# Layer 1 attention of a two-layer transformer block: fp32 keys and queries in place of split ones

**Profile.** The page is one execution under the profiler, slowest core; times in us unless marked ns, Lnnn a source line. Parts: engine busy times, 40 slices in busy tenths (PEclk is TensorE's granted clock), DMA queues, the critical chain, the costliest instruction groups (busy, mean ns, idle before and its releaser), DMA issues.

```text
span 436.3 us, 6823 instructions; the slowest of 8 cores (431.0 to 436.3 us)
## 1 busy us (share of the span) xinstructions
PE 342.6 (79%) x2290; PEld 302.2 (69%) x2290; DVE 341.7 (78%) x816; ACT 242.4 (56%) x459; POOL 206.3 (47%) x231
## 2 busy tenths in 40 slices
PE   0749777996999998972999993898889888663597
PEld 0626676886988887961999992677778777552375
DVE  2799897787698777647689988999999999814763
ACT  1423656864686778653475424666667766422353
POOL 3496676375364420025044323466676766713124
PEclk9956698996999999997899996889999999855579
DMA  7802012000030001020516261312443231304300
GB/s 204 282 6 68 32 49 62 35 2 0 2 143 4 2 9 40 2 96 0 194 56 234 59 236 28 96 48 99 146 146 140 63 113 59 115 0 172 116 0 6
DMA packets 8866, 34.51 MB, mean 79 GB/s; under 512 B 1472, under 2 KB 2048, under 8 KB 7424
## 3 DMA queue, kind: packets, MB, share of 16 engines
q1 hardware_dynamic: 8832, 34.08, 23.3%
HBM read 33.95 MB, written 0.07 MB: 78 GB/s over the span
## 4 chain that ended last, share of the span: by engine, by line
DVE 39%; PE 28%; issue 16%; POOL 7%; ACT 4%; DMA 3%; SPq 2%; DVEq 0%; POOLq 0%; ACTq 0%
PE PS L184 7%; PE PS L185 7%; PE PS L186 7%; DVE KN L1545 4%; PE PS L546 3%; DVE stat L1527 2%; POOL rr L1824 2%; DVE PT_lo L1296 2%; DVE KN L1273 2%; DVE MX L1372 2%; DVE W_lo L1427 2%; DMA W_raw<-in_w_groups 2%; DVE V L1188 2%; DVE QT_hi L1495 1%; DMA mu<-in_mask_up 1%
## 5 line engine op out<-in xcount | busy, mean ns | idle before, releaser
L1824 POOL TENSOR_TENSOR rr<-vv,vec 128x2 f32<-128x2 f32 (+1 forms) x44 | 36.5, 830 | 3.5
L904 ACT ACTIVATE prob<-PS,NM,RQ 128x640 f32<-128x640 f32 (+1 forms) x32 | 29.9, 935 | 11.1 <-DVE NM L1375 11.0
L1899 POOL TENSOR_TENSOR W_lo<-W_raw,W_hi 128x1024 fp32r<-128x1024 f32 x8 | 20.7, 2591 | 32.5 <-ACT W_hi L954 32.5
L1545 DVE TENSOR_SCALAR KN<-KN,mv,rr 128x128 f32<-128x128 f32 (+1 forms) x64 | 33.7, 574 | 2.4 <-POOL rr L1824 2.3
L890 ACT ACTIVATE prob<-prob,RC 128x640 f32<-128x640 f32 (+1 forms) x32 | 28.2, 881 | 13.0 <-DVE RC L1291 12.9
L1296 DVE TENSOR_TENSOR PT_lo<-PS,PT_hi 128x640 fp32r<-128x640 f32 (+1 forms) x32 | 28.4, 886 | 7.0 <-ACT PT_hi L884 6.9
L1372 DVE TENSOR_REDUCE MX<-PS 128x1 f32<-128x640 f32 (+1 forms) x32 | 28.2, 882 | 5.7 <-PE PS L537 5.6
L184 PE MATMUL PS<-KT_hi,QT_hi 128*128 128x512 f32 x80 | 29.8, 373 | 3.6 <-DVE QT_lo L1250 3.0
L546 PE MATMUL PS<-ident,prob 128*128 128x128 f32 x176 | 25.7, 283 | 7.0 <-DVE PT_lo L1296 7.0
L184 PE MATMUL PS<-PT_hi,V_hi 128*128 128x256 f32 x96 | 29.9, 312 | 1.4 <-DVE PT_lo L1296 1.3
L184 PE MATMUL PS<-W_hi,ctx_hi 128*128 128x256 f32 x96 | 29.4, 306 | 1.2 <-DVE ctx_lo L1328 1.1
(11 more groups left out here) (273 smaller groups left out, 1284.8 us busy)
## 6 DMA issues: line engine op xcount, KB each, us to landing
W_raw<-in_w_experts SPq DMA_DIRECT2D x8, 1024.0 KB, 5.1
W_raw<-in_w_groups SPq DMA_DIRECT2D x14, 512.0 KB, 6.5
W_raw<-in_w_groups SPq DMA_DIRECT2D x8, 768.0 KB, 5.7
W_raw<-in_w_groups SPq DMA_DIRECT2D x3, 1024.0 KB, 6.2
W_raw<-in_w_experts SPq DMA_DIRECT2D x5, 608.0 KB, 5.6
W_raw<-in_w_groups SPq DMA_DIRECT2D x8, 256.0 KB, 5.7
XS<-in_w_experts SPq DMA_DIRECT2D x2, 608.0 KB, 4.2
V<-in_w_experts SPq DMA_DIRECT2D x1, 608.0 KB, 5.3
```

Of the source, the lines that this page charges most:

```text
L904: nc.scalar.activation(probs[t][:, 0:w], PS[:, base:base + w], ACT.Exp, bias=NM[:, u % 4, 0:1], scale=RQ[:, col:col + 1], accum_out=SM[:, ...
L1545: last = nc.vector.tensor_scalar(kn[:, m, :], raw[:, m, :], mv[0:rows_, n % 2, m, 0:1], rr[0:rows_, n % 2, m:m + 1], ALU.subtract, ALU.mult)
L1824: nc.gpsimd.tensor_tensor(root, vv[0:rows_, n % 2, 0:blocks], minus_half[0:rows_, :].broadcast_to([rows_, blocks]), ALU.pow).then_inc(L["r ...
```

**Starting point.**

| what | value |
|---|---|
| time, median of 3 runs | 438.92 us (438.76 to 459.29) |
| profiled execution, span of its slowest core (core 4) | 436.3 us |
| spans of the eight cores in it | 431.0 to 436.3 us |
| PE busy | 342.6 us, 79% |
| DVE busy | 341.7 us, 78% |
| ACT busy | 242.4 us, 56% |
| POOL busy | 206.3 us, 47% |
| 320 to 340 us: DVE, PE, POOL, ACT busy | 19.05, 17.61, 14.82, 13.37 us |

**Task.**

```python
ln_out = _ln(x)
q  = _ln(fp8_linear(ln_out, wq))      # (b, s, g, hpg, d)
k  = _ln(fp8_linear(ln_out, wk))      # (b, s, g, d)
v  = fp8_linear(ln_out, wv)
core = gqa(q, k, v)                    # softmax(q k^T / sqrt(d)) v
qx = _ln(fp8_linear(ln_out, wqx))
kx, vx = split(cond @ w_kv_x)
kx = _ln(kx)
xout = gqa(qx, kx, vx)
return fp8_linear(concat(core, xout), wproj)
```

**Modification.** Layer 0's key, value, probability and output arrays now live in a scope that ends, and K1 and Q1 are laid over them; the arrays of the last stage that were views of OT become views of QT. t_vec1 writes K1 and Q1 in fp32. t_hi1 and t_lo1 are gone on DVE and POOL, with their semaphores, and score1 makes one fp32 matmul for each product.

```diff
+        with ExitStack() as attention0:
+            ...
+            KT = Split(sb0("KT_hi", [P, 2, KEYS], F32R), sb0("KT_lo", [P, 2, KEYS], F32R))
+            ...
+        K1, Q1 = sb("K1", [P, 2, KEYS]), sb("Q1", [P, 2, T])
...
             def score1(i):
-                pe.wait_ge(L1["t_lo"], 4 * i + 4)
+                pe.wait_ge(L1["t_vec"], 4 * i + 4)
                 if i >= 1:
                     pe.wait_ge(L1["prob"], i)
-                q = QT[:, i % 2, 0, :]
-                product(nc, PS[:, 0:NCTX], q[:, P:2 * P], KT[:, i % 2, 0:NCTX], True, True)
-                product(nc, PS[:, NCTX:KEYS], q[:, 0:P], KT[:, i % 2, NCTX:KEYS], True, True)\
+                nc.tensor.matmul(PS[:, 0:NCTX], Q1[:, i % 2, P:2 * P], K1[:, i % 2, 0:NCTX], start=True, stop=True)
+                nc.tensor.matmul(PS[:, NCTX:KEYS], Q1[:, i % 2, 0:P], K1[:, i % 2, NCTX:KEYS], start=True, stop=True)\
                     .then_inc(L1["scores"], 1)
...
 # t_vec1, ACT
-                if n >= 2:
-                    act.wait_ge(L1["t_lo"], n - 1)
-                tv, src = TV[:, n % 2, 0:256], turned1[n % 2]
+                src = turned1[n % 2]
                 if k == 2:
                     for m in range(2):
-                        last = nc.scalar.activation(tv[:, m * P:(m + 1) * P], ...
+                        last = nc.scalar.activation(Q1[:, i % 2, m * P:(m + 1) * P], ...
                 else:
-                    last = nc.scalar.activation(tv, src, ACT.Identity, ...
+                    at = (0, 256, None, NCTX)[k]
+                    last = nc.scalar.activation(K1[:, i % 2, at:at + 256], src, ACT.Identity, ...
...
 # DVE, slot i
                 if now:
-                    t_hi1(i, 2)
-                    t_lo1(i, 2)
-                    t_hi1(i, 3)
-                    t_lo1(i, 3)
                 if old:
                     smooth_out1(i - 1)
...
                     front1(i + 1, 1)
-                if new:
-                    t_hi1(i + 1, 0)
                 if now:
                     rsum1(i)
...
                     back1(i + 1, 2)
-                    t_hi1(i + 1, 1)
                     back1(i + 1, 3)
...
 # POOL, slot i
                     rstd1(i + 1, 2)
-                    t_lo1(i + 1, 0)
                     rstd1(i + 1, 3)
-                    t_lo1(i + 1, 1)
```

More of the change, by code:

```diff
@@ L77 @@
               "v_hi roped rope_sum norm t_hi rowmax nmax rsum pt_lo o_lo x_done w_lo wo_lo var rstd v_lo t_lo").split()
-ATTN1_SEMS = ("proj raw sums aggr var rstd norm turned t_vec t_hi t_lo c_hi c_lo wo_hi wo_lo scores nmax prob rsum "
+ATTN1_SEMS = ("proj raw sums aggr var rstd norm turned t_vec c_hi c_lo wo_hi wo_lo scores nmax prob rsum "
               "pnorm pt pt_out outt o_mul o_bf o_exp o_magic o_add o_q y x_scaled k_scaled x_done").split()
@@ L219, in build @@
         QT = Split(sb("QT_hi", [P, 2, 4, T], F32R), sb("QT_lo", [P, 2, 4, T], F32R))
[L220 to L223, removed]
         V1 = sb("V1", [P, 3, KEY_TILES, P])
@@ L253, in build, with sb0 @@
         RT = [sb(f"RT{i}", [P, NE1]) for i in range(4)]
+        with ExitStack() as attention0:
+            def sb0(name, shape, dt=F32):
+                return attention0.enter_context(nc.sbuf_tensor(name, shape, dt))
+            KT = Split(sb0("KT_hi", [P, 2, KEYS], F32R), sb0("KT_lo", [P, 2, KEYS], F32R))
+            V = Split(sb0("V_hi", [P, 2, KEY_TILES, P], F32R), sb0("V_lo", [P, 2, KEY_TILES, P], F32R))
+            PT = Split(sb0("PT_hi", [P, 2, KEY_TILES, T], F32R), sb0("PT_lo", [P, 2, KEY_TILES, T], F32R))
+            OT = Split(sb0("OT_hi", [P, 2, 4, T], F32R), sb0("OT_lo", [P, 2, 4, T], F32R))
+        K1, Q1 = sb("K1", [P, 2, KEYS]), sb("Q1", [P, 2, T])
         PS = stack.enter_context(nc.psum_tensor("PS", [P, 8 * BANK], F32))
@@ L271, in build @@
         XG = prob[:, 0:HC * G1 * OWN].rearrange("p (c g n) -> p c g n", c=HC, g=G1)
-        XGs = OT[:, 0, :, :].view("p a n -> p (a n)").view("p (c g n) -> p c g n", c=HC, g=G1)
+        XGs = QT[:, 0, :, :].view("p a n -> p (a n)").view("p (c g n) -> p c g n", c=HC, g=G1)
         weT = TV[0:NE1, 0, 0:OWN]
@@ L277, in build @@
         act_f = KN[0:OWN, 1, 512:512 + 2 * I1].rearrange("p (e n) -> p e n", e=2)
-        act_T = OT[0:IH, 1, 0, :].view("p (e n) -> p e n", e=2)
+        act_T = QT[0:IH, 1, 0, :].view("p (e n) -> p e n", e=2)
         UP1, DN1 = HC * 2 * I1, 2 * H
@@ L1019, in t_vec1 @@
                 act.wait_ge(L1["turned"], n + 1)
-                if n >= 2:
-                    act.wait_ge(L1["t_lo"], n - 1)
-                tv, src = TV[:, n % 2, 0:256], turned1[n % 2]
+                src = turned1[n % 2]
                 if k == 2:
                     for m in range(2):
-                        last = nc.scalar.activation(tv[:, m * P:(m + 1) * P], src[:, m * P:(m + 1) * P], ACT.Identity,
+                        last = nc.scalar.activation(Q1[:, i % 2, m * P:(m + 1) * P], src[:, m * P:(m + 1) * P], ACT.Identity,
                                                     bias=q_ln[:, 2 * m + 1:2 * m + 2], scale=q_ln[:, 2 * m:2 * m + 1])
@@ L1028, in t_vec1 @@
                     v = V_KXLN if k < 2 else V_KLN
-                    last = nc.scalar.activation(tv, src, ACT.Identity, bias=vec[:, v + 1:v + 2], scale=vec[:, v:v + 1])
+                    at = (0, 256, None, NCTX)[k]
+                    last = nc.scalar.activation(K1[:, i % 2, at:at + 256], src, ACT.Identity, bias=vec[:, v + 1:v + 2], scale=vec[:, v:v + 1])
                 last.then_inc(L1["t_vec"], 1)
@@ L1547, in back1 @@
                 last.then_inc(L1["norm"], 1)
[L1549 to L1563, removed]
             def max1(i):
@@ L1660, in _ @@
                     front1(i + 1, 0)
-                if now:
-                    t_hi1(i, 2)
-                    t_lo1(i, 2)
-                    t_hi1(i, 3)
-                    t_lo1(i, 3)
                 if old:
@@ L1919, in rstd1 @@
                 rstd(L1, 1, n, blocks, rows_, mv[0:rows_, n % 2, 0:blocks, 1], rr[0:rows_, n % 2, 0:blocks])
[L1921 to L1928, removed]
             def quantise_out1(i):
```

**Effect.** Run time went down by 2.4%.

The changed kernel takes 427.66 us (median of 4, 427.12 to 428.12), the kernel before 439.22 us (median of 4, 438.76 to 459.29). The ratio is 0.9761, 95% interval [0.9735, 0.9788]: 2.4% faster, 10.5 us by that ratio. (The interval leaves out executions in which one die ran disturbed, such as the one of 459.29 us.)

What follows compares the result with a forecast made beforehand. The prediction took DVE's in-order stream to bound layer 1's attention, with PE becoming nearly co-bound. Savings of 0.47 + 0.44 + 0.33 = 1.2 us, cut to about 1.05 a group, give 8.4 us over eight groups: 430.5 us, range 427 to 435.

Steps and rivals of the forecast that it cites:

- DVE's in-order stream bounds the stage, PE waits for it: Layer 1's attention: DVE is busy over nine tenths of each group and PE waits for its normalised tiles.
- POOL's subtractions stretch back1: Key subtractions lengthen back1 beside them: queries 1.52 us against an estimated 1.05 without, token keys 1.01 instead of 0.57.
- Cut to 1.05 us because POOL's second rstd ends last: Per group, the 1.2 us from both back1 and the cast between shrinks to about 1.05, POOL's second rstd ending last.
- The four passes ahead of the next back1 (two casts and two subtractions of queries and token keys, on DVE) are worth nothing: They stand beside POOL's rstd and 2.38 us weight split; back1 ends after the split anyway, so the saving moves with POOL.
- The cast of the first context keys is hidden: On DVE, this removed cast sits where DVE would wait for the exponentials anyway, so removing it gains nothing.
- The fp32 scores take 1.46 us: On PE, new scores equal six 256-column fp32 instructions, 1.46 us, a few tenths more; the 1.23 us wait only just absorbs it.
- Eight groups give 8.4 us: Whole layer 1 attention: about 1.05 us saved per group, over eight groups, gives 8.4 us.

**Why the prediction came out right in size and where its steps missed.**

Forecast were 430.5 us in a range of 427 to 435, measured 427.66, near the lower edge. The forecast gave 0.53 to a change within 2% and 0.44 to one of more; it was 2.4%. The kernel works through eight groups in a pipeline, and the period is the time from one group to the next.

The main cause of the 2.4%, about 8 us of the 10, is that each group of layer 1's attention starts 0.96 us sooner after the one before (13.81 to 12.85 us), and 0.8 us of it comes from the removed casts (DVE) and subtractions (POOL) of the context keys. The subtractions held up what ran beside them on DVE, and the casts cost something only in their company. With these four passes put back alone the period was 13.65 us and the durations of before returned to the hundredth (back1 of the queries 1.52 us, of the token keys 1.01 us, POOL's second rstd 0.92 us).

Point by point:

- "DVE's in-order stream bounds the stage, PE waits for it": right. With the fp32 scores alone in the kernel before, PE's work was longer, its wait for the tile that DVE normalises shorter (1.23 to 0.96 us), and the time the same, ratio 0.999 [0.9971, 1.001].
- "POOL's subtractions stretch back1" (DVE's normalising pass): right in kind and size. Estimated without them were 1.05 us for the queries and 0.57 us for the token keys, measured 1.11 and 0.59. The three terms (the two stretches and the cast between them), forecast 0.47 + 0.44 + 0.33 = 1.2 us, measured 0.41 + 0.42 + 0.41 = 1.24 us.
- "Cut to 1.05 us because POOL's second rstd ends last": this step failed. POOL's second rstd ended at 330.98, before DVE's back1 of the queries (331.19), and cost nothing. The limit was one step further: front1 (the mean and variance) of the next group starts 0.34 us late, waiting for ACT's copy of the projection. Left of 1.24 us were 0.82.
- "The four passes ahead of the next back1 (two casts and two subtractions of queries and token keys, on DVE) are worth nothing": nearly. POOL's rstd took 0.83 us beside them and 0.69 us without them, and 0.15 us a group came with their removal: 13.80 against 13.65 us between two kernels that differ in them and the waits on them alone. What they cost depends on the surroundings: put back alone into the changed kernel they cost 0.42 or 0.93 us a group, since there the last of them starts within 0.01 us of POOL's weight split (2.36 us) or 0.11 us behind it, and whichever starts first makes the other wait.
- "The cast of the first context keys is hidden": right, and the other cast too when alone. With both put back alone the period stayed at 12.85 us, but the second one met the weight split in the last group and took 2.2 us there instead of 0.28.
- "The fp32 scores take 1.46 us": measured 1.45 us, and PE's wait fell to 0.42 us, nearly gone, as forecast.
- "Eight groups give 8.4 us": the kernel gained 10.5. As means over the eight cores' profiled spans it gained 10.1 us: 1.3 ahead of the first group's maximum (DVE's first step behind the scores), 5.6 in the next six groups, 1.6 in the last group and 1.6 behind it. The first three belong to the groups. In the first, the time from ACT's copy of the first queries to the maximum fell from 11.35 to 10.15 us, and it was 11.4 us too on the two cores of the kernel before whose clock stayed full there, so this part is not the clock. The last 1.6 us go with it: no instruction behind the last maximum was changed except views of other addresses, yet that stretch fell from 51.3 to 49.7 us. It takes 48.8 us on the changed kernel's cores with a mean clock of 0.79 in it and 50.2 to 50.4 at 0.76; in the kernel before it takes 50.3 to 51.6 us at 0.70 to 0.74 and 52.3 to 52.4 at 0.66. In the last group the clock has a share as well: in the changed kernel it took 12.2 to 12.3 us on the four cores at full clock and 13.3 to 13.5 us on those at 0.87; from that we estimate 0.3 us of its 1.6 (mean clock of that group 0.94 against 0.90 before).

So about 8 us came from the attention, near the 8.4 forecast, and about 2 us from the granted clock, for which the sum has no term. The 8 us alone would have given about 431 us, 1.8% faster: in the range, but within 2%, the likelier outcome of the forecast. That the change came to more than 2% was the clock, and as far as the forecast goes, luck.

The last group also shows a collision that the forecast did not see. In the changed kernel its weight split starts just ahead of back1 of the token keys and blocks it, on all eight cores. Core 0 of the changed kernel:

```profile
366.43 2.41 POOL L1890 TENSOR_TENSOR W_lo<-W_raw,W_hi 128x1024 fp32r<-128x1024 f32 x1
366.56 2.62 DVE L1549 TENSOR_SCALAR KN<-SQ,mv,rr 128x128 f32<-128x128 f32 x2
```

And core 1 of the kernel with the casts and subtractions of the context keys put back, where the split comes behind back1:

```profile
373.21 1.01 DVE L1550 TENSOR_SCALAR KN<-SQ,mv,rr 128x128 f32<-128x128 f32 x2
374.10 2.35 POOL L1900 TENSOR_TENSOR W_lo<-W_raw,W_hi 128x1024 fp32r<-128x1024 f32 x1
```

There, and on five more cores, the last group took 11.2 us, all at full clock, against 12.2 us or more in the changed kernel; on the other two cores the split met back1 again, and it took 13.6 and 15.2 us. (In the kernel before, the split blocked that back1 on four cores, 15.1 to 15.3 us, and the first of the removed casts on the other four, 13.3 to 14.2 us.)

Core 0 of the kernel before, in stretches of 5 us (busy time of PE, PEld, DVE, ACT and POOL, then the granted clock, DMA share and GB/s), around its last maximum at 382.1 us:

```profile
380.00:385.00 5.00, 1.54 (x6) 1.12 (x6) 2.67 (x8) 1.65 (x5) 1.29 (x2) 0.64 0.00 0
385.00:390.00 5.00, 3.85 (x20) 3.55 (x21) 0.00 (x0) 1.52 (x3) 0.10 (x1) 0.68 0.00 0
```

And core 0 of the changed kernel, around its last maximum at 371.9 us:

```profile
370.00:375.00 5.00, 1.68 (x6) 0.68 (x4) 2.33 (x7) 2.06 (x6) 1.39 (x2) 1.00 0.00 0
375.00:380.00 5.00, 3.38 (x26) 2.98 (x26) 0.55 (x2) 1.38 (x3) 0.00 (x0) 1.00 0.00 0
```

PE does the same transposes and weighted values there, but partly at the lower of its two levels (1.2 GHz) before and at the higher (2.4 GHz) after. Why the clock stays up longer is open. In the changed kernel PE was busier ahead of it, 19.14 of 20 us between 320 and 340 us against 17.61 before, but that does not explain it: with the four DVE passes put back alone PE was busy for 17.2 to 18.3 of the same 20 us, and the stretch at full clock lasted 99.0 to 116.1 us, in the changed kernel 95.6 to 109.2 us. With the two casts put back alone PE was as busy as in the changed kernel, and the stretch lasted 95.6 to 99.0 us.

The Trainium skill, "SBUF — State Buffer", section "Who interferes with whom", says that VectorE and GpSimd share one pair of ports as an exclusive lock, taken by GpSimd operations, by VectorE copies and tensor_scalars in a two-port mode and, against GpSimd operations that read SBUF, by VectorE operations with two SBUF inputs, and that the order of issue decides who blocks. The traces here agree: back1 (a tensor_scalar) stretched to 2.64 us beside a split of 2.36, and a two-input subtraction on DVE took 0.43 us when it started first and 2.54 us when POOL's split had started 0.11 us before it. The Trainium skill's "FP8 and Floating Point Precision", section "TensorE Precision Notes", counts four passes for true fp32; here an fp32 product of 512 and one of 256 columns took 1.45 us together, and the split products of three matmuls each that they replaced 1.21 us (338.47 to 339.68):

```profile
338.47 0.40 PE L184 MATMUL PS<-KT_hi,QT_hi 128*128 128x512 f32 x1
...
339.17 0.28 PE L184 MATMUL PS<-KT_hi,QT_hi 128*128 128x256 f32 x1
...
339.40 0.28 PE L186 MATMUL PS<-KT_hi,QT_lo 128*128 128x256 f32 x1
```

From start to start the 512 columns took 0.70 us in three matmuls (338.47 to 339.17) and 0.86 us in fp32 (321.87 to 322.73), that is 3.7 of the 0.23 us that one of the three took. The page's four is near that.

**What to carry to other kernels.**

When DVE and POOL work side by side, price a removed pass by what it holds up on the other engine, not by its length: look for neighbours that take longer beside it than elsewhere (1.52 against 1.11 us, 1.01 against 0.59), and follow the freed time to the next wait, which here took a third of it (0.42 of 1.24 us). Passes put back one at a time into the faster kernel need not show what they cost in the slower one; leave out the same group of passes from both sides, as 13.80 against 13.65 us did here. Where the new timing lets a long POOL operation and a DVE operation start together, the period can take two values rather than one. And look at the last pass of the loop by itself: its neighbours differ, and here the weight split blocked an operation that it leaves alone in the other groups.

**What was unexpected about the hardware.**

- Two operations of DVE and POOL that start within 0.01 us go either way from group to group on the same core: with the four DVE passes put back alone, the period jumps between 13.27 and 13.78 us.
- Passes put back can shorten a group. With the casts and subtractions of the context keys put back, the last group took 11.2 us on six cores, against 12.2 us or more in the kernel without them.
- A POOL subtraction over 128x256 that reads one array twice takes 0.61 us, over two arrays 0.73 or 0.74 us; the difference of about 0.12 us, twice a group, cost 0.24 us a group (period 13.18 against 13.42 us).
- POOL's rstd, which works on two numbers a partition, takes 0.69 us alone and 0.83 to 0.97 us beside a DVE cast or subtraction.
